# Emptying the expert row table: 13 copies issued by ScalarE become 39 thirds issued by SyncE

## The chip, the cores and the metric

One core of a Trainium2 chip runs the kernel. The metric is device time in microseconds (us) of one execution. The kernel before took 490.06 us, the median of three runs (488.43 to 490.28 us). One profiled execution of it, from which every row below comes, took 488.63 us.

## What is computed

A decoder layer with the norm behind each part, on 16 batches of 100 tokens of width 256, everything in float32:

```
x = layernorm(x + self_attention(x))            # 16 heads of 16, rotary positions
x = layernorm(x + cross_attention(x, ctx))      # 16 heads of 64, causal and length masks
x = layernorm(x + moe(x))                       # 14 experts, 256 -> 512 -> 256, top 1
logits = x @ router_w; e = argmax(logits); gate = softmax(logits)[e]
moe(x) = gate * (gelu(x @ w1[e] + b1[e]) @ w2[e] + b2[e])
```

## The kernel before, in words

**Two blocks.** A first block does both attentions, the two norms and the routing for all 16 batches (13 tiles of up to 125 tokens). A second block, `experts_block`, runs the experts over blocks of 128 rows.

**The row table.** Between the two lies `rows` (named `expert_rows` in the profile), a table in device memory with 15 slices (14 experts and one spare), each with `CAP` = 1,664 rows of 258 floats. The routing gives each token a row of its expert's slice, and GpSimd scatters the finished tokens there (step `scatter`, L1009 to L1020). Rows that no token takes must hold zeros and an index out of range, so the whole table is first filled from a constant of 128 such rows, `c_empty`. Chunk j of that filling (`empty(j)`, L1034 to L1036) is one copy from device memory to device memory: 128 rows in each of the 15 slices, 132,096 bytes a slice, the same constant as source of all. There are 13 chunks. Two chunks share a semaphore, `emptied[j // 2]`, and a scatter waits for those of all chunks that its tokens can reach (L1011, L1012).

**The order of the work.** `STEPS` is a list of 1,727 named steps, written out by hand. Each of the five engines walks the whole list and does the steps that are its own, with a `do(step)` function; a step first waits for the semaphores of what it needs. So the list sets the order on each engine, and the semaphores set the time. The sequencer of an engine takes its instructions strictly in order: a wait, or a transfer that takes long to issue, holds back all that the same engine has behind it.

**ScalarE (L1026 to L1149)** does the exponentials of the softmax (`exp`, L1105), half of the copies out of the accumulation banks (`copy_a` L1114, `V_out_a` L1084, and others), and the first half of the attention outputs (`o_hi`, L1115 to L1130). In the kernel before, the step `o_hi.s.b.1` of batches 2 to 14 also issues the filling copy `empty(b - 2)` (L1129, L1130), on ScalarE's own transfer queue. The first 13 of these go out between the second batch's attention and the last.

**SyncE (L805 to L917)** only issues transfers. From the list it has `x_load` (a tile of the input, L816), `c_load` (a tile of the context, L825 to L829, several transfers, the length read ahead of each), and `move` (L831 to L836): `move.b.c.t` takes the rows of batch b out of the value tile `v_tile` (tile t, half c) and puts them into `vX`. `move` waits until the tile is written and until `pv.x.(b-2).c` has read the same buffer. `v_tile` has one buffer for each half: the step that writes the next tile into it (`V_out_a` on ScalarE, L1084, or `V_out_v` on VectorE, L1269) waits until the moves out of the last one have landed (L729 to L731). All transfers of SyncE go through one queue, those of ScalarE through another.

**TensorE (L1420 to L1692)** does the projections (`three`, L1430), the scores (L1624, L1647), the turns of the probabilities (L1658) and the products with the values (L1679, L1687). The projections take two banks in turn: a projection waits until the step that reads its bank's last content is done (L1449 to L1456).

Of the kernel before, what the change touches and what calls it, by code (L numbers as in the profile page):

```python
# [113 lines left out]
exp.s.5.1.0 pv.s.4.1 inv.s.5.0 scores.x.0.0 norm.s.5.0.0 o_hi.s.4.1 exp.s.5.1.1 K_out_v.1.1 v_out.6 o_lo.s.4.1
max.x.0.0.0 max.x.0.0.1 norm.s.5.0.1 turn.s.5.0.0 out.3 inv.s.5.1 exp.x.0.0.0 scores.x.0.1 norm.s.5.1.0 copy_v.s.5.0.0
added.s.3 turn.s.5.0.1 K.1.2 copy_a.s.5.0.1 exp.x.0.0.1 rot_sum.5 stats.s.3 max.x.0.1.0 rstd.s.3 norm.s.5.1.1 qkT.5
qkT_out_a.5 ln.s.3 turn.s.5.1.0 inv.x.0.0 copy_v.s.5.1.0 K_out_v.1.2 max.x.0.1.1 scores.x.1.0 exp.x.0.1.0 turn.s.5.1.1
K.1.3 x_load.7 exp.x.0.1.1 max.x.1.0.0 yT.3 norm.x.0.0.0 copy_v.s.5.1.1 turn.x.0.0.0 exp.x.1.0.0 pv.s.5.1 o_hi.s.5.1
inv.x.0.1 bias.x.0 norm.x.0.0.1 norm.x.0.1.0 norm.x.0.1.1 yT_out_v.3 Q.1.0 Q_out_a.1.0 K_out_a.1.3 max.x.1.0.1
copy_v.x.0.0.0 o_lo.s.5.1 turn.x.0.0.1 scores.x.1.1 copy_v.x.0.0.1 pv.x.0.0 max.x.1.1.0 turn.x.0.1.0 copy_v.x.0.1.0  # L120
move.2.0.1 V.2.0 max.x.1.1.1 exp.x.1.0.1 o_hi.x.0.0 exp.x.1.1.0 inv.x.1.0 keys_p.6 norm.x.1.0.0 turn.x.0.1.1 Q.1.1
copy_v.x.0.1.1 o_lo.x.0.0 exp.x.1.1.1 turn.x.1.0.0 copy_v.x.1.0.0 Q_out_a.1.1 V_out_a.2.0 pv.x.0.1 scores.s.6.0
inv.x.1.1 max.s.6.0.0 norm.x.1.0.1 norm.x.1.1.0 bias.s.4 turn.x.1.0.1 o_hi.x.0.1 move.2.1.1 xT.6 xT_hi.6 exp.s.6.0.0
Q.1.2 copy_v.x.1.0.1 o_lo.x.0.1 move.2.0.2 pv.x.1.0 xT_lo.6 mask.2 max.s.6.0.1 max.s.6.1.0 Q_out_v.1.2 turn.x.1.1.0
move.3.0.2 V.2.1 v.7 exp.s.6.0.1 inv.s.6.0 copy_a.x.1.1.0 o_hi.x.1.0 max.s.6.1.1 o_lo.x.1.0 V_out_v.2.1 norm.x.1.1.1
turn.x.1.1.1 copy_a.x.1.1.1 exp.s.6.1.0 scores.x.2.0 move.2.1.2 max.x.2.0.0 v_out.7 max.x.2.0.1 norm.s.6.0.0
norm.s.6.0.1 pv.x.1.1 turn.s.6.0.0 move.3.1.2 qk.6 copy_v.s.6.0.0 o_hi.x.1.1 exp.s.6.1.1 o_lo.x.1.1 turn.s.6.0.1
qk_out.6 inv.s.6.1 wo.0 exp.x.2.0.0 exp.x.2.0.1 bias.x.1 bias.s.5 norm.s.6.1.0 norm.s.6.1.1 bias.x.2 copy_v.s.6.0.1
turn.s.6.1.0 Q.1.3 copy_a.s.6.1.0 added.x.0 inv.x.2.0 rot.6 mask.3 rT.0 turn.s.6.1.1 copy_v.s.6.1.1 rT_out_a.0
Q_out_a.1.3 logits.0 pv.s.6.1 logits_out.0 rot_sum.6 stats.x.0 cT.4 o_hi.s.6.1 cT_hi.4 qkT.6 norm.x.2.0.0 rstd.x.0  # L130
cT_lo.4 o_lo.s.6.1 c_load.6 scores.x.2.1 qkT_out_a.6 xT.7 keys_v.7 max.x.2.1.0 turn.x.2.0.0 xT_hi.7 out.4
copy_a.x.2.0.0 exp.x.2.1.0 scores.x.3.0 xT_lo.7 max.x.2.1.1 ln.x.0 added.s.4 stats.s.4 exp.x.2.1.1 norm.x.2.0.1
turn.x.2.0.1 V.3.0 max.x.3.0.0 copy_a.x.2.0.1 rstd.s.4 exp.x.3.0.0 inv.x.2.1 ln.s.4 x_load.8 pv.x.2.0 o_hi.x.2.0
norm.x.2.1.0 V_out_v.3.0 mask.4 max.x.3.0.1 yT.4 norm.x.2.1.1 move.3.0.3 yT_out_a.4 v.8 move.4.0.3 o_lo.x.2.0
exp.x.3.0.1 turn.x.2.1.0 qk.7 copy_v.x.2.1.0 v_out.8 qk_out.7 inv.x.3.0 turn.x.2.1.1 V.3.1 copy_a.x.2.1.1 rot.7
norm.x.3.0.0 pv.x.2.1 V_out_a.3.1 norm.x.3.0.1 turn.x.3.0.0 move.3.1.3 o_hi.x.2.1 rot_sum.7 scores.s.7.0
copy_a.x.3.0.0 move.4.1.3 o_lo.x.2.1 qkT.7 max.s.7.0.0 max.s.7.0.1 max.s.7.1.0 max.s.7.1.1 turn.x.3.0.1 qkT_out_a.7
wo.1 copy_v.x.3.0.1 exp.s.7.0.0 exp.s.7.0.1 cT.5 exp.s.7.1.0 added.x.1 inv.s.7.0 pv.x.3.0 c_load.7 norm.s.7.0.0
scores.x.3.1 rT.1 exp.s.7.1.1 norm.s.7.0.1 turn.s.7.0.0 scores.x.4.0 stats.x.1 inv.s.7.1 max.x.3.1.0 cT_hi.5
copy_a.s.7.0.0 exp.x.3.1.0 rT_out_v.1 cT_lo.5 logits.1 turn.s.7.0.1 V.4.0 max.x.3.1.1 max.x.4.0.0 copy_v.s.7.0.1  # L140
max.x.4.0.1 logits_out.1 norm.s.7.1.0 norm.s.7.1.1 rstd.x.1 top.0 choose.0 scale.0 exp.x.3.1.1 V_out_a.4.0
turn.s.7.1.0 K.2.0 copy_a.s.7.1.0 o_hi.x.3.0 move.5.0.4 gate.0 exp.x.4.0.0 turn.s.7.1.1 K.2.1 inv.x.3.1 K_out_v.2.0
count.0 copy_v.s.7.1.1 exp.x.4.0.1 K_out_a.2.1 bias.x.3 norm.x.3.1.0 norm.x.3.1.1 bias.s.6 bias.s.7 rank.0
scores.x.4.1 o_lo.x.3.0 pv.s.7.1 place.0 keys_p.8 scatter.0 max.x.4.1.0 max.x.4.1.1 turn.x.3.1.0 exp.x.4.1.0
o_hi.s.7.1 K.2.2 copy_v.x.3.1.0 inv.x.4.0 norm.x.4.0.0 turn.x.3.1.1 K.2.3 copy_v.x.3.1.1 o_lo.s.7.1 pv.x.3.1
K_out_a.2.2 exp.x.4.1.1 keys_v.9 scores.s.8.0 turn.x.4.0.0 o_hi.x.3.1 K_out_a.2.3 o_lo.x.3.1 max.s.8.0.0 max.s.8.0.1
out.5 copy_a.x.4.0.0 v.9 exp.s.8.0.0 added.s.5 inv.x.4.1 stats.s.5 v_out.9 ln.x.1 norm.x.4.0.1 turn.x.4.0.1 wo.2
exp.s.8.0.1 max.s.8.1.0 norm.x.4.1.0 norm.x.4.1.1 rstd.s.5 copy_v.x.4.0.1 inv.s.8.0 ln.s.5 added.x.2 turn.x.4.1.0
x_load.9 yT.5 pv.x.4.0 yT_out_a.5 exp.s.8.1.0 copy_v.x.4.1.0 turn.x.4.1.1 move.6.0.4 rT.2 stats.x.2 max.s.8.1.1
copy_v.x.4.1.1 rT_out_v.2 norm.s.8.0.0 norm.s.8.0.1 Q.2.0 exp.s.8.1.1 turn.s.8.0.0 Q_out_a.2.0 o_hi.x.4.0 scores.s.9.0  # L150
max.s.9.0.0 exp.s.9.0.0 logits.2 logits_out.2 copy_v.s.8.0.0 max.s.9.0.1 max.s.9.1.0 Q.2.1 turn.s.8.0.1 inv.s.8.1
norm.s.8.1.0 bias.x.4 norm.s.8.1.1 Q_out_a.2.1 V.4.1 xT.8 copy_v.s.8.0.1 turn.s.8.1.0 o_lo.x.4.0 pv.x.4.1 V_out_a.4.1
move.5.1.4 xT_hi.8 max.s.9.1.1 xT_lo.8 Q.2.2 Q_out_v.2.2 exp.s.9.0.1 inv.s.9.0 move.6.1.4 copy_a.s.8.1.0 turn.s.8.1.1
# [11 lines left out]
max.x.6.0.0 max.x.6.0.1 qk.9 gate.1 exp.s.10.1.1 cT_hi.7 c_load.9 copy_a.s.10.0.0 o_hi.x.5.0 turn.s.10.0.1 cT_lo.7
v.11 rstd.s.7 id.3 inv.s.10.1 qk_out.9 o_lo.x.5.0 rank.1 norm.s.10.1.0 scores.x.6.1 place.1 rot.9 max.x.6.1.0 v_out.11
max.x.6.1.1 ln.s.7 x_load.11 norm.s.10.1.1 copy_a.s.10.0.1 exp.x.6.0.0 exp.x.6.0.1 inv.x.6.0 pv.x.5.1 o_hi.x.5.1
turn.s.10.1.0 copy_a.s.10.1.0 move.7.1.5 K.3.0 K_out_a.3.0 turn.s.10.1.1 exp.x.6.1.0 exp.x.6.1.1 K.3.1 norm.x.6.0.0
o_lo.x.5.1 copy_v.s.10.1.1 rot_sum.9 norm.x.6.0.1 pv.s.10.1 K_out_v.3.1 qkT.9 turn.x.6.0.0 qkT_out_a.9 copy_a.x.6.0.0
o_hi.s.10.1 K.3.2 turn.x.6.0.1 copy_v.x.6.0.1 keys_v.11 o_lo.s.10.1 K.3.3 K_out_a.3.2 K_out_a.3.3 inv.x.6.1 yT.7  # L170
# [1892 lines left out]
```

How the kernel before makes its waits and increments, by code:

```python
    def __call__(self, sem, value):  # L369
        if self.seen.get(id(sem), 0) < value:
            self.seen[id(sem)] = value
            self.engine.wait_ge(sem, value)
# [551 lines left out]
                def check(b):  # L924
                    wait(lens_in, 16)
                    length = pool.value_load(len_row[0:1, b:b + 1])
                    with pool.If(length <= 0):
                        step, dma = fix_step, fix_dma[b]
                        pool.memset(fix_b[:, :], 0.0).then_inc(step, 1)
                        pool.wait_ge(step, 5 * b + 1)
                        pool.dma_start(fix_a[:, :], ctx[b, 0:P, :]).then_inc(dma, 16)
                        pool.dma_start(fix_b[0:TK - 2 * P, :], ctx[b, 2 * P:TK, :]).then_inc(dma, 16)
                        pool.wait_ge(dma, 32)
                        pool.tensor_tensor(fix_b[:, :], fix_a[:, :], fix_b[:, :], ALU.add).then_inc(step, 1)
                        pool.wait_ge(step, 5 * b + 2)
                        pool.dma_start(fix_a[:, :], ctx[b, P:2 * P, :]).then_inc(dma, 16)
                        pool.wait_ge(dma, 48)
                        pool.tensor_tensor(fix_b[:, :], fix_a[:, :], fix_b[:, :], ALU.add).then_inc(step, 1)
                        pool.wait_ge(step, 5 * b + 3)
                        pool.partition_all_reduce(fix_a[:, :], fix_b[:, :], P, bass.bass_isa.ReduceOp.add).then_inc(step, 1)
                        pool.wait_ge(step, 5 * b + 4)
```

## Time and profile before

| what | value |
|---|---|
| median of three runs | 490.06 us (488.43 to 490.28) |
| the profiled execution's own time | 488.63 us |
| its span, first instruction to last | 486.8 us |
| TensorE busy, of the span | 455.1 us, 93% |
| ScalarE busy | 309.3 us, 64% |
| VectorE busy | 343.7 us, 71% |
| granted clock of TensorE, mean | 0.987 of full speed |

The profiled execution is one of many; its own time is 1.43 us under the median of the three runs and inside their range. Its span lacks 1.8 us that lie around the instructions. An engine counts as busy while it computes; issuing a transfer, branching and waiting are not counted. A matmul's end is modelled, so a busy TensorE is not TensorE at its peak. In rows of time, the numbers ahead of an engine's name are the start in us from the span's begin and the duration in us; in square brackets stands how long the engine was idle before, and what ended that. "ACTq" and "SPq" are the sequencers of ScalarE and SyncE.

### The profile page before, as it was taken

The numbers are of one execution on the slowest core, as the hardware profiler recorded it, in microseconds if no ns is written. First come the engines' busy times: TensorE is split into PE (matmuls) and PEld (weight loads), VectorE is DVE, ScalarE is ACT, GpSimd is POOL, SyncE is SP. The second block draws the span as 40 slices with busy tenths as digits, with TensorE's granted clock in tenths as the row PEclk, the third lists the DMA queues.
The fourth block names the chain that finished last, engine by engine and source line by source line (L and its number), as shares of the span: only waits on it lengthen the run. The fifth ranks groups of instructions, "written<-read, shape, count | busy, mean of one in ns | idle before, by whom it ended". The sixth has DMA issues, their size and how long they took to land. (4 is left out here: it accounts for less than half of the span.)

```text
span 486.8 us, 12730 instructions
## 1 busy us (share of the span) xinstructions
PE 455.1 (93%) x4467; PEld 393.7 (81%) x4467; DVE 343.7 (71%) x967; ACT 309.3 (64%) x1407; POOL 217.8 (45%) x300
## 2 busy tenths in 40 slices
...
GB/s 197 169 183 24 62 196 128 222 184 44 119 119 29 173 18 185 190 72 173 89 157 130 76 32 180 53 181 49 31 40 58 237 365 141 195 377 371 373 55 18
DMA packets 43548, 69.32 MB, mean 142 GB/s; under 512 B 12289, under 2 KB 33782, under 8 KB 42765
## 3 DMA queue, kind: packets, MB, share of 16 engines
...
## 5 line engine op out<-in xcount | busy, mean ns | idle before, releaser
L1105 ACT ACTIVATE probs<-bank,neg_max 100x100 f32<-100x100 f32 x512 | 169.8, 369 | 20.9 <-DVE neg_max L1242 17.4
L997 POOL TENSOR_TENSOR probs<-probs,row_inv 100x400 f32<-100x400 f32 x128 | 113.7, 903 | 153.6 <-DVE row_inv L1247 153.5
L1105 ACT ACTIVATION_READ_ACCUMULATOR probs<-bank,neg_max 100x1 f32 x512 | 118.4, 231 | 0.0
L1242 DVE TENSOR_REDUCE neg_max<-bank 100x4 f32<-100x400 f32 x128 | 69.0, 563 | 14.2 <-PE bank L1624 8.5
L1658 PE MATMUL bank<-ident,probs 100*100 100x100 f32 x512 | 66.6, 252 | 1.9 <-POOL probs L997 1.0
L1658 PEld LDWEIGHTS bank<-ident,probs 100*100 100x100 f32 x512 | 50.2, 128 | 12.3 <-issue 2.8
L1114 ACT COPY probsT<-bank 100x400 f32<-100x400 f32 x62 | 31.1, 501 | 33.4 <-PE bank L1658 32.1
L1515 PE MATMUL bank<-yT,W_Q 128*128 128x250 f32 (+1 forms) x224 | 49.3, 363 | 0.0
L1254 DVE COPY probsT<-bank 100x400 f32<-100x400 f32 x66 | 37.5, 568 | 16.0 <-PE bank L1658 14.7
L1430 PE MATMUL bank<-cT_h,W_K 128*128 128x250 f32 (+1 forms) x224 | 44.6, 286 | 0.6 <-DVE cT_l L1178 0.6
L1515 PEld LDWEIGHTS bank<-yT,W_Q 128*128 128x128 f32 x224 | 38.8, 190 | 4.1 <-issue 0.3
L1430 PE MATMUL bank<-W_O,oX_h 128*125 128x256 f32 (+1 forms) x224 | 41.2, 284 | 0.0
L1430 PEld LDWEIGHTS bank<-cT_h,W_K 128*128 128x128 f32 x224 | 36.1, 190 | 1.0 <-DVE W_K L1161 0.9
L1430 PE MATMUL bank<-W_self,xT_h 128*100 128x256 f32 (+2 forms) x116 | 32.3, 367 | 4.0 <-DVE kX L1168 3.9
L1430 PE MATMUL bank<-W_V,cT_h 128*125 128x512 f32 (+1 forms) x104 | 35.3, 421 | 0.6 <-DVE v_tile L1269 0.5
L1430 PEld LDWEIGHTS bank<-W_O,oX_h 128*125 128x125 f32 (+1 forms) x224 | 33.9, 184 | 0.2
L1842 PEld LDWEIGHTS bank<-xTs,w 128*128 128x128 f32 x256 | 30.5, 192 | 1.9 <-issue 1.0
L1842 PE MATMUL bank<-xTs,w 128*128 128x128 f32 x256 | 31.1, 276 | 0.7 <-ACT xTs L1881 0.4
L1430 PE MATMUL bank<-W_O,oX_l 128*125 128x256 f32 (+1 forms) x112 | 31.4, 280 | 0.0
L1430 PE MATMUL bank<-cT_l,W_K 128*128 128x250 f32 (+1 forms) x112 | 31.2, 279 | 0.0
L1647 PE MATMUL bank<-kX,qX 64*100 64x100 f32 x512 | 30.4, 258 | 0.0
L1853 PE MATMUL bank<-w,hT 128*128 128x256 f32 x128 | 29.9, 379 | 0.0
...
## 6 DMA issues: line engine op xcount, KB each, us to landing
expert_rows<-c_empty ACTq DMA_DIRECT2D x13, 1935.0 KB, 8.8
...
```

The lines of the kernel that those rows point to most:

```text
L997: probs_ready.mark(pool.tensor_tensor(v, v, r, ALU.mult), step)
L1105: i = act.activation(probs[:, k % SLOTS, w], sc_bank[p % 2 * 2 + u][0:T, w], ACT.Exp, bias=neg_max[:, k % SLOTS, h:h + 1], accum_out=row_s ...
L1114: copied[kind].mark(act.copy(probsT[:, k % SLOTS, :], pt_bank[0:T, 0:UW]), step)
L1242: max_ready.mark(dve.tensor_reduce(neg_max[:, k % SLOTS, :], src, AX_X, ALU.max, negate=True), step)
L1254: copied[kind].mark(dve.tensor_copy(probsT[:, k % SLOTS, :], pt_bank[0:T, 0:UW]), step)
L1430: i = pe.matmul(ps, lefts[a][k], rights[b][k], start=(k == 0 and q == 0), stop=(k == n - 1 and q == 2))
L1515: i = pe.matmul(ps[:, h * w:(h + 1) * w], W_Q[:, c, m * P:(m + 1) * P], yT[:, c, 0:w], start=(c == 0), stop=(c == KC - 1))
L1647: i = pe.matmul(two[u][0:T, h * T:(h + 1) * T], qX[r, c * UH + h, t], kX[r, c * UH + h, t], start=False, stop=(h == UH - 1), skip_group_ch ...
L1658: i = pe.transpose(pt_bank[0:T, h * T:(h + 1) * T], probs[:, k % SLOTS, h * T:(h + 1) * T], ident[0:T, 0:T])
L1842: i = pe.matmul(h_bank[n % 2][:, f * P:(f + 1) * P], w[:, c, f * P:(f + 1) * P], xTs[:, n % SLOTS_X, c, :], start=(c == 0), stop=(c == KC ...
L1853: i = pe.matmul(y_bank[n % 2][:, 0:D], hT[:, n % SLOTS_X, f, :], w[:, f, :], start=(f == 0), stop=(f == FT - 1))
```

## The change

The filling is taken out of ScalarE's `o_hi` and becomes a step of its own kind, `empty.n`, on SyncE. Each chunk j is cut by slices into three parts: part n fills chunk n // 3 in slices 5·(n % 3) to 5·(n % 3) + 4. The 39 steps stand in the list behind 39 `o_hi` steps in a row, from `o_hi.s.2.1` on; all other steps keep their order. The new step waits for nothing. The scatter waits for 48 a chunk where it waited for 16.

```
+EMPTY_PARTS = 3
+EMPTY_EXPERTS = (NE + 1) // EMPTY_PARTS
...
+yT_out_a.0 v.4 copy_a.s.2.1.1 max.s.3.0.1 exp.s.3.0.0 pv.s.2.1 wr_sum.0 max.s.3.1.0 v_out.4 o_hi.s.2.1 empty.0 xT.4
...
+max.x.1.1.0 turn.x.0.1.0 copy_v.x.0.1.0 move.2.0.1 V.2.0 max.x.1.1.1 exp.x.1.0.1 o_hi.x.0.0 empty.4 exp.x.1.1.0
...
+o_hi.x.0.1 empty.5 move.2.1.1 xT.6 xT_hi.6 exp.s.6.0.0 Q.1.2 copy_v.x.1.0.1 o_lo.x.0.1 move.2.0.2 pv.x.1.0 xT_lo.6
...
+o_hi.x.1.0 empty.6 max.s.6.1.1 o_lo.x.1.0 V_out_v.2.1 norm.x.1.1.1 turn.x.1.1.1 copy_a.x.1.1.1 exp.s.6.1.0
...
+exp.x.11.1.0 exp.x.11.1.1 V_out_a.10.1 turn.x.11.0.0 move.12.1.10 pv.s.15.1 o_hi.s.15.1 empty.35 Q.5.1 inv.x.11.1
...
+copy_a.x.11.1.1 Q_out_a.5.3 pv.x.11.0 o_hi.x.11.0 empty.36 cT_hi.12 scores.x.12.0 move.13.0.10 mask.13 o_lo.x.11.0
+scores.x.12.1 max.x.12.0.0 max.x.12.0.1 exp.x.12.0.0 pv.x.11.1 V.11.0 o_hi.x.11.1 empty.37 move.13.1.10 exp.x.12.0.1
...
+ln.x.8 stats.s.12 rT_out_v.8 max.x.13.0.1 pv.x.12.0 rstd.s.12 norm.x.12.1.1 turn.x.12.1.0 o_hi.x.12.0 empty.38
...
+                    elif kind == "empty":
+
+                        j, experts = n // EMPTY_PARTS, slice(n % EMPTY_PARTS * EMPTY_EXPERTS, (n % EMPTY_PARTS + 1) * EMPTY_EXPERTS)
+                        chunk = rows.rearrange("(e j r) w -> e j (r w)", e=NE + 1, r=P)[experts, j, :]
+                        sp.dma_start(chunk, c_empty.rearrange("(o r) w -> o (r w)", o=1).broadcast_to([EMPTY_EXPERTS, P * ROW])).then_inc(emptied[j // 2], 16)
...
-                            wait(emptied[j], 16 * min(2, CAP // P - 2 * j))
+                            wait(emptied[j], 16 * EMPTY_PARTS * min(2, CAP // P - 2 * j))
...
-                def empty(j):
-                    chunk = rows.rearrange("(e j r) w -> e j (r w)", e=NE + 1, r=P)[:, j, :]
-                    act.dma_start(chunk, c_empty.rearrange("(o r) w -> o (r w)", o=1).broadcast_to([NE + 1, P * ROW])).then_inc(emptied[j // 2], 16)
...
-                        if side == "s" and c == 1 and 2 <= b <= CAP // P + 1:
-                            empty(b - 2)
```

## Rows read from the trace of the kernel before

**Rows 1.** The page: the span, and each engine's busy time.
```profile
span 486.8 us, 12730 instructions
...
PE 455.1 (93%) x4467; PEld 393.7 (81%) x4467; DVE 343.7 (71%) x967; ACT 309.3 (64%) x1407; POOL 217.8 (45%) x300
```

**Rows 2.** Busy time of each engine in the stretch from 60 to 415 us.
```profile
60.00:415.00 355.00, 350.67 (x3734) 304.09 (x3732) 258.40 (x746) 250.34 (x1191) 158.15 (x202) 1.00 0.37 126
```

**Rows 3.** The chain of waits that ended last: its first steps, start and length.
```profile
415.42 0.02 issue
...
416.02 3.81 PE bank L1842 x32
```

**Rows 4.** TensorE's waits from 60 to 415 us: total, times, longest.
```profile
PE bank L1602 <- DVE so_far L1398: 1.1, 2, 0.8
...
PE bank L1609 <- ACT rT L1076: 0.4, 1, 0.4
...
PE bank L1658 <- ACT probsT L1114: 0.3, 1, 0.3
```

**Rows 5.** Line L1036, the filling copies: duration of an issue, minimum, median and maximum in ns.
```profile
L1036 ACTq DMA_DIRECT2D expert_rows<-c_empty x13: 853/861/966, 65.8 to 314.7; - x13
```

**Rows 6.** The page's transfer issues: the filling copies, KB each, us to landing.
```profile
expert_rows<-c_empty ACTq DMA_DIRECT2D x13, 1935.0 KB, 8.8
```

**Rows 7.** ScalarE in order of time, around two of the thirteen issues.
```profile
65.80 0.97 ACTq L1036 DMA_DIRECT2D expert_rows<-c_empty  x1
...
66.81 0.37 ACT L1073 CAST xT_h<-bank 128x250 fp32r<-128x250 f32 x1 [0.49 <-PE bank L1474]
...
262.96 0.85 ACTq L1036 DMA_DIRECT2D expert_rows<-c_empty  x1
...
263.93 0.59 ACT L1084 COPY v_tile<-bank 125x512 f32<-125x512 f32 x1 [0.59 <-issue]
```

**Rows 8.** Stretches: one whole copy (issued at 79.80), and one 125-row input load.
```profile
81.70:86.50 4.80, 4.80 (x46) 4.09 (x45) 4.24 (x11) 2.22 (x6) 1.65 (x2) 1.00 0.92 367
...
173.40:173.90 0.50, 0.50 (x6) 0.48 (x5) 0.50 (x2) 0.50 (x5) 0.00 (x0) 1.00 0.34 121
```

**Rows 9.** SyncE's issues of lines L816 and L836: minimum, median, maximum in ns.
```profile
L816 SPq DMA_DIRECT2D xs<-in_x_dram x13: 258/264/392, 0.7 to 249.7; - x13
...
L836 SPq DMA_DIRECT2D vX<-v_tile x50: 687/762/1020, 48.4 to 382.1; - x50
```

**Rows 10.** SyncE's waits from 60 to 360 us, the two longest.
```profile
SPq L816 <- DVE y L1319: 67.3, 9, 15.8
SPq L836 <- PE bank L1687: 60.4, 12, 12.4
```

**Rows 11.** Line L1019, the scatters: their durations, first and last start.
```profile
L1019 POOL DMA_INDIRECT expert_rows<-y,place_i x13: 988/1279/1428, 161.5 to 413.9; - x13
```

**Rows 12.** Order of time, 105 to 121 us: SyncE, ScalarE, VectorE and TensorE.
```profile
105.77 0.79 SPq L836 DMA_DIRECT2D vX<-v_tile  x1
...
111.62 0.59 ACT L1084 COPY v_tile<-bank 125x512 f32<-125x512 f32 x1 [1.04 <-DMA vX<-v_tile]
...
117.23 0.68 DVE L1269 COPY v_tile<-bank 125x512 f32<-125x512 f32 x1
119.22 0.57 DVE L1242 TENSOR_REDUCE neg_max<-bank 100x4 f32<-100x400 f32 x1 [1.31 <-PE bank L1647]
...
120.29 0.71 PE L1430 MATMUL bank<-W_self,xT_h 128*125 128x512 f32 x2
```

**Rows 13.** Order of time, 336 to 353 us: SyncE, ScalarE and TensorE.
```profile
336.32 0.72 SPq L836 DMA_DIRECT2D vX<-v_tile  x1
...
344.33 0.81 SPq L836 DMA_DIRECT2D vX<-v_tile  x1
...
349.20 0.61 ACT L1084 COPY v_tile<-bank 125x512 f32<-125x512 f32 x1
...
352.02 0.46 PE L1430 MATMUL bank<-W_self,oS_h 128*100 128x256 f32 x2
```

More of the change, by code:

```diff
@@ L114 @@
[L114 to L153, printed above, removed]
@@ new lines @@
+exp.s.7.0.1 cT.5 exp.s.7.1.0 added.x.1 inv.s.7.0 pv.x.3.0 c_load.7 norm.s.7.0.0 scores.x.3.1 rT.1 exp.s.7.1.1
+norm.s.7.0.1 turn.s.7.0.0 scores.x.4.0 stats.x.1 inv.s.7.1 max.x.3.1.0 cT_hi.5 copy_a.s.7.0.0 exp.x.3.1.0 rT_out_v.1
+cT_lo.5 logits.1 turn.s.7.0.1 V.4.0 max.x.3.1.1 max.x.4.0.0 copy_v.s.7.0.1 max.x.4.0.1 logits_out.1 norm.s.7.1.0
+norm.s.7.1.1 rstd.x.1 top.0 choose.0 scale.0 exp.x.3.1.1 V_out_a.4.0 turn.s.7.1.0 K.2.0 copy_a.s.7.1.0 o_hi.x.3.0
+empty.11 move.5.0.4 gate.0 exp.x.4.0.0 turn.s.7.1.1 K.2.1 inv.x.3.1 K_out_v.2.0 count.0 copy_v.s.7.1.1 exp.x.4.0.1
@@ L163 @@
+V.5.0 copy_a.x.5.0.1 norm.x.5.1.0 norm.x.5.1.1 bias.x.5 id.2 exp.s.10.0.0 max.s.10.1.0 logits_out.3 yT.6 o_lo.s.9.1
+pv.x.5.0 top.1 scale.1 V_out_v.5.0 yT_out_a.6 exp.s.10.0.1 move.6.0.5 turn.x.5.1.0 out.7 choose.1 V.5.1 exp.s.10.1.0
 copy_v.x.5.1.0 inv.s.10.0 added.s.7 scatter.1 norm.s.10.0.0 max.s.10.1.1 count.1 V_out_v.5.1 xT.9 xT_hi.9 turn.x.5.1.1
 copy_a.x.5.1.1 ln.x.3 scores.x.6.0 xT_lo.9 stats.s.7 norm.s.10.0.1 move.6.1.5 cT.7 move.7.0.5 turn.s.10.0.0
[L165 removed]
@@ L166 @@
[L166 to L170, printed above, removed]
@@ L206 @@
-turn.s.14.0.1 wo.7 copy_v.s.14.0.1 ln.x.6 exp.x.10.0.0 Q_out_a.4.3 ln.s.10 added.x.7 max.x.10.0.1 norm.s.14.1.0
-turn.s.14.1.0 copy_a.s.14.1.0 yT.10 scores.x.10.1 max.x.10.1.0 yT_out_a.10 rT.7 norm.s.14.1.1 bias.s.11 bias.x.9
-exp.x.10.0.1 max.x.10.1.1 inv.x.10.0 norm.x.10.0.0 norm.x.10.0.1 turn.s.14.1.1 V.9.0 rT_out_a.7 logits.7
-copy_a.s.14.1.1 pv.s.14.1 exp.x.10.1.0 exp.x.10.1.1 stats.x.7 V_out_v.9.0 logits_out.7 move.11.0.9 turn.x.10.0.0 V.9.1
-copy_v.x.10.0.0 top.3 o_hi.s.14.1 scatter.4 rstd.x.7 turn.x.10.0.1 V_out_a.9.1 inv.x.10.1 o_lo.s.14.1 out.11
@@ L221 @@
-Q_out_v.5.1 copy_v.x.11.0.1 norm.x.11.1.0 scatter.7 norm.x.11.1.1 bias.x.10 turn.x.11.1.0 o_lo.s.15.1 Q_out_a.5.2
-Q.5.3 copy_v.x.11.1.0 turn.x.11.1.1 cT.12 copy_a.x.11.1.1 Q_out_a.5.3 pv.x.11.0 o_hi.x.11.0 cT_hi.12 scores.x.12.0
-move.13.0.10 mask.13 o_lo.x.11.0 scores.x.12.1 max.x.12.0.0 max.x.12.0.1 exp.x.12.0.0 pv.x.11.1 V.11.0 o_hi.x.11.1
-move.13.1.10 exp.x.12.0.1 cT_lo.12 o_lo.x.11.1 wo.8 V_out_a.11.0 move.13.0.11 max.x.12.1.0 inv.x.12.0 max.x.12.1.1
-exp.x.12.1.0 exp.x.12.1.1 norm.x.12.0.0 norm.x.12.0.1 turn.x.12.0.0 added.x.8 out.12 copy_v.x.12.0.0 rT.8
@@ L236 @@
-max.x.14.0.1 max.x.14.1.0 exp.x.14.0.0 exp.x.14.0.1 inv.x.14.0 wo.10 V_out_a.12.1 mask.15 added.x.10 exp.x.14.1.0
-move.15.1.12 Q.6.2 scatter.8 scatter.9 norm.x.14.0.0 seal.0 turn.x.14.0.0 copy_a.x.14.0.0 max.x.14.1.1 exp.x.14.1.1
-Q_out_v.6.2 seal_out.0 scores.x.15.0 max.x.15.0.0 rT.10 rT_out_a.10 max.x.15.0.1 Q.6.3 exp.x.15.0.0 inv.x.14.1
-Q_out_v.6.3 norm.x.14.0.1 norm.x.14.1.0 turn.x.14.0.1 logits.10 copy_v.x.14.0.1 exp.x.15.0.1 scores.x.15.1
-norm.x.14.1.1 rows.0 turn.x.14.1.0 rows_out.0 max.x.15.1.0 inv.x.15.0 copy_a.x.14.1.0 pv.x.14.0 exp.x.15.1.0
@@ new lines @@
+qk.10 turn.s.11.1.1 qk_out.10 rot.10 wo.4 copy_a.s.11.1.1 mask.8 rot_sum.10 pv.s.11.1 added.x.4 qkT.10 o_hi.s.11.1
+empty.23 o_lo.s.11.1 qkT_out_a.10 bias.s.8 bias.x.6 keys_p.12 stats.x.4 rstd.x.4 rT.4 scores.x.7.0 max.x.7.0.0
+rT_out_a.4 logits.4 out.8 exp.x.7.0.0 logits_out.4 max.x.7.0.1 Q.3.3 added.s.8 ln.x.4 stats.s.8 exp.x.7.0.1 cT.8
+Q_out_v.3.3 cT_hi.8 c_load.10 scores.s.12.0 cT_lo.8 V.7.0 inv.x.7.0 norm.x.7.0.0 rstd.s.8 max.s.12.0.0 max.s.12.0.1
+exp.s.12.0.0 max.s.12.1.0 ln.s.8 V_out_v.7.0 turn.x.7.0.0 x_load.12 V.7.1 exp.s.12.0.1 copy_v.x.7.0.0 move.8.0.7 cT.9
@@ new lines @@
+exp.s.13.0.0 K_out_a.4.2 turn.x.8.1.0 o_lo.x.7.1 wo.5 exp.s.13.0.1 inv.s.13.0 max.s.13.1.1 copy_a.x.8.1.0 turn.x.8.1.1
+K_out_a.4.3 exp.s.13.1.0 added.x.5 mask.9 stats.x.5 out.9 copy_v.x.8.1.1 added.s.9 xT.12 exp.s.13.1.1 pv.x.8.0
+norm.s.13.0.0 norm.s.13.0.1 rstd.x.5 inv.s.13.1 norm.s.13.1.0 scores.x.9.0 move.10.0.8 xT_hi.12 o_hi.x.8.0 empty.27
+scores.x.9.1 stats.s.9 ln.x.5 max.x.9.0.0 xT_lo.12 max.x.9.0.1 rT.5 rT_out_v.5 turn.s.13.0.0 V.8.1 logits.5
+norm.s.13.1.1 copy_v.s.13.0.0 max.x.9.1.0 o_lo.x.8.0 turn.s.13.0.1 pv.x.8.1 copy_a.s.13.0.1 rstd.s.9 ln.s.9
@@ new lines @@
+V_out_v.8.1 yT.9 logits_out.5 top.2 scale.2 move.10.1.8 turn.s.13.1.0 qk.12 gate.2 o_hi.x.8.1 empty.28 yT_out_v.9
+choose.2 Q.4.0 qk_out.12 o_lo.x.8.1 copy_a.s.13.1.0 exp.x.9.0.0 exp.x.9.0.1 turn.s.13.1.1 wo.6 copy_a.s.13.1.1
+Q_out_a.4.0 rot.12 inv.x.9.0 norm.x.9.0.0 norm.x.9.0.1 max.x.9.1.1 mask.10 exp.x.9.1.0 exp.x.9.1.1 count.2 rank.2
+pv.s.13.1 rot_sum.12 added.x.6 place.2 turn.x.9.0.0 rT.6 Q.4.1 copy_a.x.9.0.0 rT_out_v.6 inv.x.9.1 o_hi.s.13.1
+empty.29 o_lo.s.13.1 turn.x.9.0.1 norm.x.9.1.0 stats.x.6 id.6 rstd.x.6 qkT.12 copy_a.x.9.0.1 scores.s.14.0
@@ new lines @@
+qkT_out_a.12 pv.x.9.0 max.s.14.0.0 Q_out_v.4.1 o_hi.x.9.0 empty.30 max.s.14.0.1 turn.x.9.1.0 copy_v.x.9.1.0
+move.11.0.8 out.10 max.s.14.1.0 max.s.14.1.1 Q.4.2 bias.x.7 bias.s.10 bias.x.8 added.s.10 stats.s.10 exp.s.14.0.0
+exp.s.14.0.1 exp.s.14.1.0 norm.x.9.1.1 turn.x.9.1.1 v.15 o_lo.x.9.0 copy_v.x.9.1.1 inv.s.14.0 v_out.15 Q_out_v.4.2
+scores.x.10.0 scatter.3 rstd.s.10 norm.s.14.0.0 norm.s.14.0.1 keys_p.15 pv.x.9.1 logits.6 turn.s.14.0.0 exp.s.14.1.1
+logits_out.6 cT.10 Q.4.3 c_load.12 o_hi.x.9.1 empty.31 cT_hi.10 move.11.1.8 copy_v.s.14.0.0 o_lo.x.9.1 inv.s.14.1
```

176 lines of the change are left out of this document (102 added, 74 removed).

## The prediction

> **What bounds the kernel now.** The page comes first [rows 1]: TensorE is busy 93% of the span and ScalarE, from which work is taken, 64%. An average hides stages, so the second view is the stretch from 60 to 415 us alone, in which the attention runs and all filling copies go out [rows 2]. There TensorE is busy 350.67 of 355.00 us at full granted clock; it is idle for 4.33 us. ScalarE is busy 250.34 us, so it is idle for 104.66 us, issue times included. The chain of waits begins only at 415.42 us and is then made of the experts' matmuls [rows 3]; what starts it is that TensorE has come to the end of the first block. So the time of the first block is TensorE's, and a change is worth what it takes from, or adds to, TensorE's idle 4.33 us. The third view is what ended that idle time [rows 4]: the longest entry is a wait for VectorE in the routing (1.1 us), and the two entries with ScalarE are 0.4 and 0.3 us.
>
> **What is taken from ScalarE.** Thirteen issues of 861 ns, the median [rows 5]: 13 × 0.861 = 11.2 us of its sequencer, between 65.8 and 315.5 us. They do hold work back: at 65.80 the issue lasts until 66.77 and the next instruction starts at 66.81; at 262.96 the issue ends at 263.81 and the copy behind it starts at 263.93 after 0.59 us for which the profile names no other cause [rows 7]. But ScalarE has 104.66 us of idle time in the stretch and TensorE waits for it for 0.7 us in all [rows 2, 4]. From below the gain is nothing. From above it is all of TensorE's idle time, 4.33 us. I take half of the 0.7 us, since not all of these waits can be due to thirteen issues: **0.3 us gained**. It lies near the lower end, because the wait rows name ScalarE so seldom.
>
> **What SyncE is given.** 39 issues. A load of SyncE takes 264 ns to issue, a move 762 ns, and the old copy with three times the slices took 861 [rows 5, 9]. By the bounds 0.264 and 0.861 these are 10 to 34 us of SyncE's sequencer; I take the upper end in the places below. SyncE waits 67.3 us for the first norm and 60.4 us for the value products [rows 10], in these two entries alone 127.7 us, so the issues lie within waits, as long as a transfer that is due does not stand right behind them. A part has no wait of its own, so SyncE issues it directly behind its predecessor in SyncE's order. On GpSimd no instruction is added; the scatter's wait for the filling has a higher count. The first scatter starts at 161.5 us and needs parts 0 to 5; part 5 follows the move at 105.77 [rows 11, 12]. The last starts at 413.9 us and needs parts up to 38, which SyncE issues before its last move, at 382.1 us [rows 9, 11]. Both have over 30 us of cover, so I cost this wait at nothing; were the cover gone, GpSimd would stop and with it the normalising of probabilities queued behind the scatter, for which TensorE waits.
>
> **What the transfers cost on the new queue.** The bytes are the same, 13 × 1,935 KB [rows 6] as 39 × 645 KB. New is that they stand in one queue with the loads and moves. The trace of before has no copy of five slices, so I bound its time. A whole copy of fifteen slices keeps 0.92 of the 16 transfer engines busy at 367 GB/s [rows 8], about one engine for each slice at 24.5 GB/s. If a part spreads as widely, its 660,480 bytes take 1.8 us; if one slice still goes through one engine, five engines work at 122 GB/s and it takes 5.4 us, as long as the whole did. The nearest row is the 125-row input load, which fills 0.34 of 16 engines at 121 GB/s [rows 8]: shapes in this kernel do not always spread. I take **5.4 us**. From the start of an issue to full transfer it took 1.9 us (issue 79.80, stretch from 81.70).
>
> The Trainium skill, "DMA: Bandwidth & Descriptors", section "Rules for kernel authors", speaks against the change here: an outermost dimension of a size under 16 confines a transfer to at most that many engines, which would be five for a part. By that rule a part takes the 5.4 us; without it, 1.8 us, and the lateness in the next paragraph would vanish. Fifteen slices at 0.92 of 16 engines agree with it.
>
> So a move behind two parts can land about 10.8 us late, and then the next write into `v_tile` waits. I looked for places where two parts stand between a move and a `V_out` that needs it soon; two are tight.
> - Parts 4 and 5 stand behind the move issued at 105.77 (0.79 us) [rows 12]. Transfer from 106.56 + 1.9 = 108.5 to 108.5 + 10.8 = 119.3; the move behind them, half a microsecond more, lands at 119.8. `V_out_v.2.1` started at 117.23, so it is 2.6 us late and ends at 120.5, where it ended at 117.91. VectorE was idle for 1.31 us behind it, which covers half. TensorE's next projection needs the bank at 120.29: 0.2 us late. Against it stands a relief at the same spot: `V_out_a.2.0` waited 1.04 us for a move that shared the engines with a filling copy, and that copy's parts are now elsewhere. TensorE showed no wait for it, so it is worth nothing.
> - Parts 35 and 36 stand behind the move at 336.32 (0.72 us) [rows 13]. Transfer from 338.9 to 349.7; the move of 344.33 lands at about 350.3, and `V_out_a.11.0` is 1.1 us late. It would end at 350.9; TensorE's next use of a freed bank is at 352.02. Nothing lost.
>
> **The sum.** −0.3 + 0.2 = −0.1 us, against the profiled execution 488.63 → 488.5 us. That execution lay 1.43 us under the median of 490.06; the same step from the median gives 490.0. As the three runs reach from 488.43 to 490.28, I give a value between the two, **489.6 us**. A difference within 0.5% (2.45 us) is about what a measurement of this kernel can't tell from no change.
>
> **The rivals.**
> - *Late value tiles decide (slower).* The mechanism is the queue in front of `V_out_v.2.1` and `V_out_a.11.0`. If the engines behind these steps have no slack and TensorE takes all of the lateness, that is 2.6 + 1.1 = 3.7 us, 493.7 us from the median. It decides from the point where `V_out_v.2.1` ends later than the 120.29 at which the bank is next wanted [rows 12]. For it: VectorE's queue holds row maxima right behind that copy. Against it: two places out of 39 parts, and idle time behind both. If parts spread over fifteen engines, this rival falls away. Chance 0.12. By the Trainium skill's rule in "DMA: Bandwidth & Descriptors", "Rules for kernel authors", the lateness would be there.
> - *ScalarE was the hidden pace (faster).* If TensorE's short waits come from the issues through VectorE and GpSimd in a chain, all of its idle 4.33 us could go: 485.7 us. For it: two issues visibly hold back ScalarE's next instruction [rows 7], and 11.2 us of sequencer time are a lot. Against it: the entries of rows 4. A part of it, over 2.45 us, would show. Chance 0.15.
> - *The change does nothing that shows (no change).* The 0.86 us of ScalarE turn into waits for TensorE, the transfers lie beside other work, and the time stays within 0.5%. This is the forecast; chance 0.73.
>
> **How the numbers follow.** Faster by over 0.5% is the second rival (0.15), slower by over 0.5% the first (0.12), the rest is 0.73. The range takes in the forecast against both the profiled execution and the median, with the larger part of each rival: from 487.0 (1.6 us under 488.6) to 492.6 (490.0 with two thirds of the 3.7 us).
>
> **What would show it.** Right: TensorE's busy time from 60 to 415 us within 1 us of 350.7; ScalarE's issues gone; no wait of GpSimd for `emptied`; each part landing 7 to 8 us after issue, at about 0.3 of the transfer engines. Wrong: parts that land in 4 us (spread widely), or waits of `V_out` for `vX` of over 3 us followed by waits of TensorE for `v_tile` (first rival), or TensorE's idle time falling by over 2 us (second).

## The result, and the profile after

The changed kernel takes **493.04 us** (median of 20 runs, 490.24 to 497.85) against 490.21 us for the kernel before (20 runs, 488.29 to 492.92). The ratio is **1.0054**, interval [1.0037, 1.0071]: a little over half a per cent slower, where 489.6 us and no change had been forecast, and 0.4 us above the top of the range. The run of 497.85 us, at a lower granted clock than the others (0.977 against 0.984 to 0.990), is a slow one and stands outside the ratio. The profiled execution of the changed kernel took 491.65 us with a span of 489.9 us, 3.1 us over the span of before [rows 1]. Line numbers have moved by 4 to 9: `V_out_v` is now at L1273, `V_out_a` at L1090, the projections L1434, the moves L840, the parts L897, the scatter L1028.

The page of the changed kernel: span, busy times, then the transfer queues (packets, MB, share of 16 engines) and the issues of the parts.

```profile
span 489.9 us, 12756 instructions
...
PE 455.5 (93%) x4467; PEld 393.7 (80%) x4467; DVE 343.8 (70%) x967; ACT 308.7 (63%) x1407; POOL 217.8 (44%) x300
...
q1 hardware_dynamic: 40864, 65.06, 39.0%
...
q10 hardware_dynamic: 150, 0.07, 0.0%
...
expert_rows<-c_empty SPq DMA_DIRECT2D x39, 645.0 KB
```

The same 4467 matmuls take the same time (455.5 against 455.1 us), so the 3.1 us are TensorE's waiting. ScalarE's queue, q10, keeps next to nothing.

Stretches of the changed kernel: start and end, length, busy time of TensorE, its weight loads, VectorE, ScalarE and GpSimd, granted clock, share of the 16 transfer engines, GB/s. The first is the stretch of [rows 2], the second the time for which parts 4 and 5 had been forecast to hold their engines.

```profile
60.00:415.00 355.00, 348.37 (x3718) 301.72 (x3716) 257.23 (x740) 250.13 (x1191) 157.19 (x201) 1.00 0.35 126
108.50:119.30 10.80, 10.80 (x121) 8.83 (x122) 6.27 (x15) 7.89 (x37) 5.86 (x8) 1.00 0.32 124
```

TensorE is idle for 6.63 us of the 355, where it was for 4.33. The second row, 0.32 of the engines at 124 GB/s, is what the forecast took for a part: five engines of sixteen (0.31) at 122 GB/s.

The **first tight place**, around parts 4 and 5. SyncE of the changed kernel in order of time (neighbouring issues of one kind are drawn into one row):

```profile
105.59 0.81 SPq L840 DMA_DIRECT2D vX<-v_tile  x1
106.44 1.53 SPq L897 DMA_DIRECT2D expert_rows<-c_empty  x2
110.76 4.91 SPq L840 DMA_DIRECT2D vX<-v_tile  x3
```

VectorE there:

```profile
116.56 0.58 DVE L1268 TENSOR_TENSOR oX_l<-bank,oX_h 128x400 fp32r<-128x400 f32 x1
120.66 0.69 DVE L1273 COPY v_tile<-bank 125x512 f32<-125x512 f32 x1 [3.52 <-DMA vX<-v_tile]
121.27 0.56 DVE L1246 TENSOR_REDUCE neg_max<-bank 100x4 f32<-100x400 f32 x1
```

And TensorE there:

```profile
119.72 0.55 PE L1662 MATMUL bank<-ident,probs 100*100 100x100 f32 x4
121.41 0.73 PE L1434 MATMUL bank<-W_self,xT_h 128*125 128x512 f32 x2 [1.14 <-DVE v_tile L1273]
...
123.27 0.52 PE L1662 MATMUL bank<-ident,probs 100*100 100x100 f32 x4 [0.20 <-DVE probsT L1258]
```

Read from top to bottom it is one chain. The move issued at 110.76 stands behind the two parts; `V_out_v.2.1`, which may write only when that move has left `v_tile`, waits 3.52 us and starts at 120.66 instead of 117.23 [rows 12]; VectorE does nothing meanwhile; TensorE wants the bank that this copy empties and waits 1.14 us, then 0.20 us more for the copy of probabilities that stands behind the late one on VectorE. The two kernels have the same matmuls in the same order, so each can be set beside its counterpart: the later kernel stood 0.24 us earlier up to this point, jumps by 1.36 us at the matmul of 120.29 [rows 12], and by 0.36 us at the turn of probabilities and 0.18 us at the projection behind it: **1.9 us**.

The **second tight place**, behind parts 35 and 36. SyncE of the changed kernel; ScalarE, with one earlier row for later use; then TensorE:

```profile
337.69 0.72 SPq L840 DMA_DIRECT2D vX<-v_tile  x1
338.45 1.57 SPq L897 DMA_DIRECT2D expert_rows<-c_empty  x2
345.76 0.87 SPq L840 DMA_DIRECT2D vX<-v_tile  x1
```

```profile
264.95 0.60 ACT L1090 COPY v_tile<-bank 125x512 f32<-125x512 f32 x1
...
350.53 0.23 ACT L1111 ACTIVATION_READ_ACCUMULATOR probs<-bank,neg_max 100x1 f32 x1
353.35 0.58 ACT L1090 COPY v_tile<-bank 125x512 f32<-125x512 f32 x1 [2.59 <-PE bank L1434]
```

```profile
353.99 0.48 PE L1434 MATMUL bank<-W_self,oS_h 128*100 128x256 f32 x2 [0.32 <-ACT v_tile L1090]
...
361.00 0.55 PE L1662 MATMUL bank<-ident,probs 100*100 100x100 f32 x4 [0.40 <-POOL probs L1006]
```

Here the name in the bracket misleads. The matmuls of the value projection had ended by about 350.6; what ended last was the move issued at 345.76, whose last share landed, by the trace's semaphore events, at 353.25, 0.10 us ahead of the copy (one experiment below, with the same wait, names the move). Matmul by matmul TensorE loses 0.54 us at the first row and 0.57 us at the second: **1.1 us**.

There is a gain as well: at the second spot of [rows 7] the jumps are −0.20 and −0.33 us. ScalarE's copy, now at 264.95, has no idle time before it. So 1.9 + 1.1 − 0.5 = 2.5 us of the 3.1 us in the span; the rest are jumps of up to 0.4 us, of which +0.28 (at 171.80) and +0.20 us (at 326.29) stand in other variants below too, and +0.37 us (at 429.15) is a wait for weights in the second block, which differs from run to run.

What the change put on SyncE and GpSimd, one line each of the changed kernel (duration in ns: minimum, median, maximum; first and last start):

```profile
L897 SPq DMA_DIRECT2D expert_rows<-c_empty x39: 714/771/832, 65.4 to 354.7; - x39
```

```profile
L1028 POOL DMA_INDIRECT expert_rows<-y,place_i x13: 988/1279/1428, 163.1 to 416.7; - x13
...
  issue: 10.0, 11
  DVE rot L679: 1.8, 1
  POOL y L1017: 0.2, 1
```

The idle time before the scatters has no entry for a transfer, and the same three entries with the same 10.0, 1.8 and 0.2 us stand in the kernel before: they do not wait for the filling.

### The profile page after: what moved, and what is told of

It is laid out like the page before. It is cut to its first block, busy times and chain, and to the rows that moved or that the text cites. A ratio compares the mean times of both kernels' runs of the same rounds, so it can differ in the third digit from the quotient of the medians.

```text
span 489.9 us, 12756 instructions
## 1 busy us (share of the span) xinstructions
PE 455.5 (93%) x4467; PEld 393.7 (80%) x4467; DVE 343.8 (70%) x967; ACT 308.7 (63%) x1407; POOL 217.8 (44%) x300
## 4 chain that ended last, share of the span: by engine, by line
PE 70%; DVE 8%; DMA 7%; issue 5%; POOL 4%; ACT 2%; SPq 1%; POOLq 1%; ACTq 0%; DVEq 0%
PE bank L1434 23%; PE bank L1662 8%; PE bank L1519 7%; PE bank L1651 5%; PE bank L1691 5%; PE bank L1846 4%; PE bank L1857 4%; PE bank L1478 2%; PE bank L1683 2%; DMA vX<-v_tile 2%; POOL probs L1006 2%; PE bank L1628 2%; DMA w<-in_L_ffn_w_dram 2%; PE bank L1646 2%; DMA expert_rows<-y,place_i 1%
## 5 line engine op out<-in xcount | busy, mean ns | idle before, releaser
L1111 ACT ACTIVATION_READ_ACCUMULATOR probs<-bank,neg_max 100x1 f32 x512 | 119.9, 234 | 0.0
L1246 DVE TENSOR_REDUCE neg_max<-bank 100x4 f32<-100x400 f32 x128 | 68.9, 562 | 12.1 <-PE bank L1628 8.2
L1434 PE MATMUL bank<-cT_h,W_K 128*128 128x250 f32 (+1 forms) x224 | 45.5, 290 | 0.0
L1434 PE MATMUL bank<-W_O,oX_h 128*125 128x256 f32 (+1 forms) x224 | 41.2, 285 | 0.0
L1434 PEld LDWEIGHTS bank<-cT_h,W_K 128*128 128x128 f32 x224 | 36.9, 194 | 0.6 <-DVE W_K L1165 0.5
L1434 PE MATMUL bank<-W_V,cT_h 128*125 128x512 f32 (+1 forms) x104 | 34.8, 416 | 1.0 <-DVE v_tile L1273 0.5
L1434 PE MATMUL bank<-W_self,xT_h 128*100 128x256 f32 (+2 forms) x116 | 31.6, 360 | 4.0 <-DVE kX L1172 2.9
L1434 PEld LDWEIGHTS bank<-W_O,oX_h 128*125 128x125 f32 (+1 forms) x224 | 33.9, 185 | 0.4
L1434 PE MATMUL bank<-cT_l,W_K 128*128 128x250 f32 (+1 forms) x112 | 31.7, 283 | 0.0
L1434 PE MATMUL bank<-W_O,oX_l 128*125 128x256 f32 (+1 forms) x112 | 31.4, 281 | 0.0
```

Source lines behind the costliest of these rows:

```text
L1111: i = act.activation(probs[:, k % SLOTS, w], sc_bank[p % 2 * 2 + u][0:T, w], ACT.Exp, bias=neg_max[:, k % SLOTS, h:h + 1], accum_out=row_s ...
L1246: max_ready.mark(dve.tensor_reduce(neg_max[:, k % SLOTS, :], src, AX_X, ALU.max, negate=True), step)
L1434: i = pe.matmul(ps, lefts[a][k], rights[b][k], start=(k == 0 and q == 0), stop=(k == n - 1 and q == 2))
```

## The experiments

Theory: a part of five slices holds five engines, the moves behind two of them come late, and the two places above cost TensorE the time. Rivals: SyncE's order or its queue as such, the mere number of issues, or many small delays all over.

**Fifteen slices, a third of the bytes of each.** The same 39 steps at the same places on SyncE; each part now takes a third of the columns of all fifteen slices.

```diff
-EMPTY_EXPERTS = (NE + 1) // EMPTY_PARTS
+EMPTY_COLS = P * ROW // EMPTY_PARTS
...
-j, experts = n // EMPTY_PARTS, slice(n % EMPTY_PARTS * EMPTY_EXPERTS, (n % EMPTY_PARTS + 1) * EMPTY_EXPERTS)
-chunk = rows.rearrange("(e j r) w -> e j (r w)", e=NE + 1, r=P)[experts, j, :]
...
+j, cols = n // EMPTY_PARTS, slice(n % EMPTY_PARTS * EMPTY_COLS, (n % EMPTY_PARTS + 1) * EMPTY_COLS)
+chunk = rows.rearrange("(e j r) w -> e j (r w)", e=NE + 1, r=P)[:, j, cols]
...
```

> Each of the 39 copies takes a third of all fifteen slices' bytes (44,032 bytes a slice) where the changed kernel takes all of five slices; same bytes, same places, same queue. Theory (a part holds five engines for 5 us and moves stand behind it on those engines): the parts spread over fifteen engines, take about 1.8 us, the VectorE copy into the value tile at 117 us no longer waits (3.5 us in the changed kernel), and the time is 0.995 to 1.001 of the kernel before. Rival (SyncE's 39 issues, or the order in one queue whatever the spread): it stays at 1.004 to 1.007.

Measured: 489.83 us, ratio to the kernel before 0.9982 [0.9962, 1.0001]. Its issues and its stretch from 60 to 415 us, in two views:

```profile
L897 SPq DMA_DIRECT2D expert_rows<-c_empty x39: 797/822/880, 65.9 to 350.6; - x39
```

```profile
60.00:415.00 355.00, 350.62 (x3738) 304.54 (x3736) 259.32 (x747) 250.20 (x1192) 158.75 (x202) 1.00 0.39 126
```

TensorE's busy time is that of before [rows 2], with as many issues on SyncE, each even longer. In its records of transfers the packets of parts 4 and 5 go fifteen at a time and take from 108.91 to 113.09, 4.2 us where they took 11.5 in the changed kernel, and VectorE's copy starts without a wait:

```profile
117.62 0.68 DVE L1273 COPY v_tile<-bank 125x512 f32<-125x512 f32 x1
```

Both losses are gone; the gain at the second spot of [rows 7] stays. So the number of slices in a part decides, and with it the number of engines, not the issues.

**Both tight places moved.** Only the list, of whose lines pieces are shown: parts 4 and 5, and part 36, go up to earlier places.

```diff
-o_hi.s.3.1 empty.1 o_lo.s.3.1
+o_hi.s.3.1 empty.1 empty.4 o_lo.s.3.1
-o_hi.s.4.1 empty.2 exp.s.5.1.1
+o_hi.s.4.1 empty.2 empty.5 exp.s.5.1.1
-o_hi.x.0.0 empty.4 exp.x.1.1.0
+o_hi.x.0.0 exp.x.1.1.0
-o_hi.x.0.1 empty.5 move.2.1.1
+o_hi.x.0.1 move.2.1.1
-o_hi.x.10.0 empty.33 o_lo.x.10.0
+o_hi.x.10.0 empty.33 empty.36 o_lo.x.10.0
-o_hi.x.11.0 empty.36 cT_hi.12
+o_hi.x.11.0 cT_hi.12
```

> The changed kernel with three list entries put elsewhere: part 4 behind part 1, part 5 behind part 2, part 36 behind part 33, where no move is wanted soon. Theory (two tight places make nearly all of the loss): TensorE's losses of 1.9 us near 121 us and of 1.1 us near 352 to 361 us are gone, and the time is 0.996 to 1.001 of the kernel before. Rival (the loss is spread over all 39 parts, the places only show its largest pieces): 1.003 to 1.006.

Measured: 490.44 us, 0.999 [0.9969, 1.0012]. VectorE of this kernel at the first place; the copy waits for nothing:

```profile
117.69 0.68 DVE L1272 COPY v_tile<-bank 125x512 f32<-125x512 f32 x1
119.62 0.57 DVE L1245 TENSOR_REDUCE neg_max<-bank 100x4 f32<-100x400 f32 x1 [1.25 <-PE bank L1650]
```

The jumps at 120.29 and right behind it, at 352.02 and at 358.44 are gone; those at 171.80 and 326.29 and the gain stay, and the wait for weights at 429.15 is 1.25 us here. With 36 parts of five slices where they were, there is no loss: it was made at these two places.

**One place each.** The same edit with parts 4 and 5 alone, and with part 36 alone.

> The changed kernel with parts 4 and 5 put behind parts 1 and 2 alone; part 36 stays. Theory (each tight place costs what TensorE's clock-for-clock comparison shows there): the 1.9 us near 121 us are gone and the 1.1 us near 352 to 361 us stay, so 1.000 to 1.003 of the kernel before. Rival (one place makes all of it, the other's lateness is made up later): 0.996 to 1.000, or no change at 1.004 to 1.006.

> The changed kernel with part 36 put behind part 33 alone; parts 4 and 5 stay. Theory: the 1.1 us near 352 to 361 us are gone, the 1.9 us near 121 us stay: 1.002 to 1.005 of the kernel before. Rival (the second place alone makes the loss): 0.996 to 1.000.

Measured: the first place alone relieved, 490.96 us, 1.0032 [1.0014, 1.005]; the second alone, 491.35 us, 1.0047 [1.003, 1.0063]. In their profiles the jumps separate cleanly: the first kernel keeps +0.70 and +0.57 us at the second place, the other +1.34, +0.38 and +0.18 us at the first. The first ratio lies above what was expected of it by 0.0002, and the two intervals overlap, so the times alone don't order the two places; the jumps do. From 60 to 362 us, by the same comparison, the first kernel loses 0.7 us against the kernel before and the second 1.6, where the changed kernel loses 2.7 and the one with both places relieved gains 0.5: the two places add up. (The first kernel's profiled execution had lost 1.5 us more before 60 us, ahead of all parts.) The late copies, VectorE's with part 36 moved and ScalarE's with parts 4 and 5 moved:

```profile
120.84 0.69 DVE L1271 COPY v_tile<-bank 125x512 f32<-125x512 f32 x1 [3.50 <-DMA vX<-v_tile]
```

```profile
352.99 0.58 ACT L1088 COPY v_tile<-bank 125x512 f32<-125x512 f32 x1 [2.75 <-DMA vX<-v_tile]
```

The second row is the one that names the move as what `V_out_a.11.0` waits for.

**Whole copies on SyncE.** Thirteen copies of fifteen slices, at the places where ScalarE had issued them; the list holds 13 such steps in place of 39.

```diff
-EMPTY_PARTS = 3
+EMPTY_PARTS = 1
```

> The 13 whole copies of the kernel before, issued by SyncE behind the same 13 steps; the division alone is undone. Theory (what hurts is two parts of 5 us in one queue ahead of a move that is wanted soon): a whole copy also takes 5 us, on fifteen engines, but never two stand in front of such a move, so 0.996 to 1.002. Rival (one queue for copies and moves is what hurts, divided or not): 1.003 to 1.010.

Measured: 490.3 us, 0.9987 [0.9968, 1.0006]. A copy in SyncE's queue, three times the bytes of a part, delays nothing that shows, and the change of queue alone costs nothing that shows. None of the thirteen stands ahead of the two late moves (the nearest are issued at 97.96, 121.42 and 315.09), so this run does not try a whole copy there; that it is the division by slices that costs, at those very places, is shown by the first experiment.

**One part more at the first place.** Part 6 goes up behind part 5, so that three parts stand ahead of the move.

```diff
-o_hi.x.0.1 empty.5 move.2.1.1
+o_hi.x.0.1 empty.5 empty.6 move.2.1.1
-o_hi.x.1.0 empty.6 max.s.6.1.1
+o_hi.x.1.0 max.s.6.1.1
```

> The changed kernel with part 6 put in front of the move that parts 4 and 5 already delay: three parts stand there in place of two. Theory (the delay is the parts' time on five engines, added up): VectorE's copy into the value tile starts about 5 us later than in the changed kernel, near 125.5 us, TensorE waits 5 us more there, and the time is 1.013 to 1.020 of the kernel before. Rival (TensorE's loss there is not from the queue): 1.004 to 1.007 as in the changed kernel.

Measured: 499.55 us, 1.0214 [1.0187, 1.0241]. VectorE, TensorE and stretches of this kernel:

```profile
125.98 0.69 DVE L1271 COPY v_tile<-bank 125x512 f32<-125x512 f32 x1 [8.22 <-DMA vX<-v_tile]
```

```profile
126.73 1.22 PE L1432 MATMUL bank<-W_self,xT_h 128*125 128x512 f32 x2 [5.83 <-DVE v_tile L1271]
```

```profile
119.00:125.00 6.00, 1.89 (x34) 1.47 (x30) 0.00 (x0) 3.05 (x17) 0.72 (x2) 1.00 0.30 113
125.00:127.00 2.00, 0.27 (x1) 0.28 (x2) 1.02 (x2) 0.00 (x0) 0.00 (x0) 0.53 0.18 69
127.00:131.00 4.00, 4.00 (x14) 3.28 (x15) 3.17 (x8) 2.00 (x12) 0.44 (x1) 0.50 0.37 119
```

The copy starts 125.98 − 120.66 = 5.32 us later than with two parts; 0.63 us of that this run had brought along (its move before stands at 106.22, not 105.59), which leaves 4.7 us for the added part. TensorE's jump is 6.06 us, the 1.36 of two parts and 4.7 more: past the cover, every microsecond of lateness is TensorE's here. The ratio lies above what was expected by 0.0014, some 0.7 us; behind the wait stand matmuls at half the granted clock, and there a further 2.4 us are lost, where the changed kernel loses 0.5.

**The five-slice parts on ScalarE.** The 39 steps at the same places in the list, issued by ScalarE.

```diff
-sp.dma_start(chunk, c_empty.rearrange("(o r) w -> o (r w)", o=1).broadcast_to([EMPTY_EXPERTS, P * ROW])).then_inc(emptied[j // 2], 16)
+act.dma_start(chunk, c_empty.rearrange("(o r) w -> o (r w)", o=1).broadcast_to([EMPTY_EXPERTS, P * ROW])).then_inc(emptied[j // 2], 16)
```

> The 39 parts of five slices at the same list places, but issued by ScalarE on its own queue; the change of engine alone is undone. Theory (moves behind parts in one queue): the move no longer stands behind parts but shares engines with them packet by packet, so the value tile waits less, 1 us or less; ScalarE has 39 issues of about 0.77 us, 30 us, of which the idle time in the attention covers nearly all: 1.000 to 1.006. Rival (the five engines are simply overfull): the wait of 3.5 us at 120 us stays and with the issues the time is 1.006 to 1.012.

Measured: 515.04 us, 1.0512 [1.0474, 1.055]. Neither expectation holds, and the miss was large, so the fifteen-slice thirds were put on ScalarE too, with the edits of the first experiment and of this one together.

> 39 copies issued by ScalarE, each a third of all fifteen slices' bytes; beside the run with ScalarE's five-slice parts (1.051) only the number of engines a part holds differs. Theory (that run lost its time because a queue of parts 5 us long on the same five engines alternated, packet by packet, with the small packets of moves and loads): each engine now has one packet of 44,032 bytes a part, a move waits 2 us at most, and the time is 1.000 to 1.006. Rival (39 issues of 0.75 us on ScalarE are what costs): 1.03 to 1.06.

Measured: 492.0 us, 1.0031 [1.0009, 1.0054]. ScalarE's waits in the two kernels (total, times, longest), five slices first, fifteen second:

```profile
ACT v_tile L1085 <- DMA vX<-v_tile: 22.2, 5, 7.9
```

```profile
ACT v_tile L1085 <- PE bank L1434: 5.4, 5, 1.6
```

Thirty-nine issues on ScalarE cost at most half a per cent, and less by the profile of the second kernel: an offset of 2.9 us stands already at 60 us, before its first part is issued (68.7 us), and 0.6 us are added from there to 362 us. In those first 60 us TensorE's granted clock is 0.70 from 33 to 39 us and 0.76 from 44 to 50 us, where it was 0.89 and 1.00 in the kernel before; why it was lower stays open, but the parts cannot be the cause. The gain at the second spot of [rows 7] is missing, as it should be with the issues back on ScalarE. The 22.2 us of the first kernel are waits for moves, in a queue of their own. ScalarE of that kernel at one of them:

```profile
233.66 0.32 ACT L1106 ACTIVATION_READ_ACCUMULATOR probs<-bank,neg_max 100x1 f32 x1
238.60 0.58 ACT L1085 COPY v_tile<-bank 125x512 f32<-125x512 f32 x1 [4.63 <-DMA vX<-v_tile]
```

In the trace's records of transfers the move that ends this wait was issued at 219.0 and landed at 238.5, and while parts are under way on the same engines, from 226 to 237 us, those engines take one packet of SyncE's queue (1 to 2 KB) and one of ScalarE's (44,032 bytes) in turn. The Trainium skill, "DMA: Bandwidth & Descriptors", section "Queues, rings and completion order", has the rule: an engine goes round the queues that hold work for it, a packet at a time. The records agree. In one queue a move waits for the parts ahead of it once; beside a second queue of long packets each of its small packets on those engines waits for a long one (1.63 us and more in these records).

## Why the prediction was wrong

**What bounds the kernel** was right: TensorE's matmuls are unchanged, and the time moved with its idle time. **The gain** was right in place and a little small: 0.3 us forecast for issues taken from ScalarE, 0.5 us measured, at one of the two spots of [rows 7].

**SyncE's issues and the scatters** were right: 771 ns for an issue, between the bounds of 264 and 861 ns, nothing lost by it; no scatter waits for the filling.

**The time of a part** was right: five engines, 0.32 of sixteen. The rule of the Trainium skill that was weighed there, "DMA: Bandwidth & Descriptors", "Rules for kernel authors" (an outermost size under 16 confines a transfer to at most that many engines), is borne out by this row and by the first experiment: fifteen slices, same bytes, no loss. The packets of parts 4 and 5 run from 107.97 to 119.50; 108.5 to 119.3 had been forecast.

**The two tight places** were named, and no third turned up. **The step that failed is the price of lateness there**, 0.2 us and nothing in the forecast, 1.9 and 1.1 us on the chip.

- First place, from 0.2 to 1.36 us: the move landed at 120.54, not 119.8 (0.74 us). In the records of transfers the last packet of the parts ends at 119.50 and not at 119.3; the move's five packets behind it on that engine end at 119.93, and the landing comes 0.61 us after them, so that "half a microsecond more" is 1.04 us. The copy started 0.12 us after the landing; TensorE stood 0.24 us earlier than before, so it wanted the bank sooner; the bank's release took 0.06 us. 0.2 + 0.74 + 0.12 + 0.24 + 0.06 = 1.36. The "idle for 1.31 us behind it" on VectorE covered nothing of this, since TensorE waits for the copy itself. That what stood behind on VectorE would be late next, and TensorE wait for it again, was not in the sum at all: 0.54 us.
- Second place: the move was to land at about 350.3, which in the later kernel's time (SyncE's move at 337.69, not 336.32 [rows 13]) is 351.7. It landed at 353.25. The packets of parts 35 and 36 took from 340.00 to 352.14, 12.1 us instead of 10.8, and the rest of the move stood behind. On three of the five engines they end by 350.92, and the move's shares land by 351.72, as forecast. On the other two, packets of a scatter (4,128 bytes, GpSimd's queue) lie between those of the parts; these end at 351.95 and 352.14, and the move's shares there land at 352.90 and 353.25. The cover was 1.1 us (350.9 against 352.02); the lateness beyond the forecast was about 1.6 us, and 0.54 us reached TensorE, followed by 0.57 us through GpSimd's normalising.

**The chances.** This is the first rival: late value tiles decide. It priced the loss at 3.7 us and the chip took 1.9 + 1.1 = 3.0 us, less the gain of 0.5. That the two are so near is in part luck: the rival had copies 2.6 and 1.1 us late and TensorE taking all of it; measured against TensorE's own time, the copies were 3.7 and 2.7 us late, and TensorE took about half. It had been given 0.12 because it needed "two places out of 39 parts". Two is what it took, and the forecast itself had the first of them 0.2 us past its cover. Where an estimate ends that near to the edge of its cover, and every correction to it (a later end of the parts, the time to landing, an earlier TensorE) goes the same way, the other side deserves closer to an even chance. The signs promised for this rival were the right ones, a wait of `V_out` for `vX` of over 3 us, followed by TensorE's for `v_tile`. ScalarE as the hidden pace is out: with its issues gone and no late moves (first, second and fourth ratios: 0.9982, 0.999, 0.9987) the gain is 0.1 to 0.2% with intervals that reach no change. None of the three is clear of the kernel before. And half a per cent, taken in the forecast for about what a measurement can't tell from no change, can be told: with twenty runs of each kernel the interval is ±0.17%.
